# A second product in three parts: rounded high and low pieces in place of one float32 product

## What was changed

`W2` and the Gelu's result are each split into a part rounded to float32r and the rest, and `mm2` sums three float32r products (high x high, high x low, low x high) in PSUM. ScalarE makes the high part of each chunk with a copy (`a_high`), VectorE the low parts of chunks 3 and 7, GpSimd those of the other six (`a_low` on both). `W2` is loaded through a staging tile in the space of `H` and split once per layer at the start. For the space, `ht_hi` and `ht_lo` have two buffers by group instead of three by layer, and several tiles of the first layer share memory (`adj_i` with `kept`, `pt0` with `h0`, `zo` with `hn0`, `junk0` with `U0`), with waits for it. The lists of all engines are put in a new order.

```diff
...
-        w2 = sb("w2", [L, MC, D])
+        w2_hi = sb("w2_hi", [L, MC, D], F32R)
+        w2_lo = sb("w2_lo", [L, MC, D], F32R)
...
-        ht_hi = sb("ht_hi", [L, DC, G * P], F32R)
-        ht_lo = sb("ht_lo", [L, DC, G * P], F32R)
+        ht_hi = sb("ht_hi", [2, DC, G * P], F32R)
+        ht_lo = sb("ht_lo", [2, DC, G * P], F32R)
         A = sb("A", [3, G * P])
+        a_hi = sb("a_hi", [3, G * P], F32R)
+        a_lo = sb("a_lo", [3, G * P], F32R)
...
+        LOW_ON_VECTOR = [3, 7]
+        LOW_ON_GPSIMD = [m for m in range(MC) if m not in LOW_ON_VECTOR]
...
+            def a_low(k, l, m):
+                if not here(k):
+                    return
+                at, free = (l * MC + m) % 3, chunks_before(k, l, m)
+                pool.wait_ge(s["a_hi_made"], value(seq(k, l) * MC + m + 1))
+                if some(free):
+                    pool.wait_ge(s["mm2_made"], value(free))
+                pool.tensor_tensor(a_lo[:, at], A[:, at], a_hi[:, at].bitcast(F32), ALU.subtract).then_inc(s["a_lo_gpsimd"], 1)
...
+            def a_high(k, l, m):
+                if not here(k):
+                    return
+                c, at = seq(k, l) * MC + m, (l * MC + m) % 3
+                act.wait_ge(s["gelu_made"], value(c + 1))
+                act.activation(a_hi[:, at], A[:, at], ACT.Copy).then_inc(s["a_hi_made"], 1)
...
+            def a_low(k, l, m):
...
+                dve.wait_ge(s["a_hi_made"], value(seq(k, l) * MC + m + 1))
+                if some(free):
+                    dve.wait_ge(s["mm2_made"], value(free))
+                tt(a_lo[:, at], A[:, at], a_hi[:, at].bitcast(F32), ALU.subtract).then_inc(s["a_lo_vector"], 1)
...
             def mm2(k, l, m):
                 if not here(k):
                     return
-                c = seq(k, l) * MC + m
+                n, at = seq(k, l), (l * MC + m) % 3
                 if m == 0:
                     if peeled(k, 0):
-                        pe.wait_ge(s_w2[l], 16)
-                    if some(seq(k, l)):
-                        pe.wait_ge(s["y_made"], value(seq(k, l)))
-                pe.wait_ge(s["gelu_made"], value(c + 1))
-                for g in range(G):
-                    last = pe.matmul(ps_ff[g // 2][:, g % 2 * D:(g % 2 + 1) * D], A[:, (l * MC + m) % 3, g * P:(g + 1) * P], w2[:, l, m],
-                                     start=(m == 0 and g % 2 == 0), stop=(m == MC - 1 and g % 2 == 1), skip_group_check=True)
+                        pe.wait_ge(s["w2_split"], l + 1)
+                    if some(n):
+                        pe.wait_ge(s["y_made"], value(n))
+                if m in LOW_ON_VECTOR:
+                    pe.wait_ge(s["a_lo_vector"], value(n * len(LOW_ON_VECTOR) + LOW_ON_VECTOR.index(m) + 1))
+                else:
+                    pe.wait_ge(s["a_lo_gpsimd"], value(n * len(LOW_ON_GPSIMD) + LOW_ON_GPSIMD.index(m) + 1))
+                for g in range(G):
+                    out_g, cols = ps_ff[g // 2][:, g % 2 * D:(g % 2 + 1) * D], slice(g * P, (g + 1) * P)
+                    first, final = m == 0 and g % 2 == 0, m == MC - 1 and g % 2 == 1
+                    pe.matmul(out_g, a_hi[:, at, cols], w2_hi[:, l, m], start=first, stop=False, skip_group_check=True)
+                    pe.matmul(out_g, a_hi[:, at, cols], w2_lo[:, l, m], start=False, stop=False, skip_group_check=True)
+                    last = pe.matmul(out_g, a_lo[:, at, cols], w2_hi[:, l, m], start=False, stop=final, skip_group_check=True)
                 last.then_inc(s["mm2_made"], 1)
...
```

More of the change, by code:

```diff
@@ L80, in earlier, with before_last @@
     return 0 if peeled(k, 0) else seq(k - 1, l) + 1
+def before_last(k, l):
+    if isinstance(k, At):
+        return seq(k, l) - 1
+    at = L * k + (L + 1) * l - 1
+    return sum(L * kk + (L + 1) * ll < at for kk in range(NG) for ll in range(L))
 def ready(k, l):
@@ L160, in build_program @@
         wh_sb = sb("wh_sb", [G, D])
-        junk0 = sb("junk0", [G, D], BF16)
         U0 = sb("U0", [G, P])
+        junk0 = [U0[:, g].bitcast(BF16) for g in range(G)]
         kept = sb("kept", [G, P])
-        pt0 = sb("pt0", [G * P])
-        zo = sb("zo", [G, D])
+        adj_i = kept
+        pt0 = h0[:].rearrange("p c n -> p (c n)")
+        zo = hn0
         el = sb("el", [G, D])
@@ L302, in iteration @@
             def iteration(i):
-                load_adj(i + 3)
+                if peeled(i, -2):
+                    load_w2(1)
+                load_mask(i, 0)
+                park_mask(i + 1)
+                load_mask(i - 1, 1)
+                store_x1(i)
+                load_mask(i - 2, 2)
                 if peeled(i, -2):
                     load_w1(1)
-                store_x1(i + 1)
-                load_mask(i + 2, 0)
+                load_adj(i + 2)
                 if peeled(i, -2):
                     load_w1(2)
[L310 to L314, removed]
                 if peeled(i, -2):
                     load_w2(2)
-                load_mask(i, 2)
+                load_x(i + 2)
             schedule(iteration, sp)
@@ L372, in h_scale @@
                 pool.wait_ge(s["h_norm"], value(seq(k, l) + 1))
+                if peeled(k, 0) and l == 1:
+                    pool.wait_ge(s["w2_split"], L)
                 if some(k) and l < L - 1:
@@ L407, in y_bias @@
                     return
+                if peeled(k, 0) and l == 0:
+                    pool.wait_ge(s["w1_split"], L)
                 if not peeled(k, 0):
@@ L435, in iteration @@
                 h_bias(i + 2, 0, 0)
+                a_low(i + 2, 0, 4)
+                h_scale(i + 1, 1, 0)
                 h_bias(i + 2, 0, 1)
-                h_scale(i + 1, 1, 0)
-                y_coefs(i + 2, 0)
-                h_coefs(i, 2)
+                a_low(i + 2, 0, 5)
+                a_low(i + 2, 0, 6)
+                h_bias(i + 1, 1, 0)
+                h_scale(i + 1, 1, 1)
+                h_bias(i + 1, 1, 1)
                 y_scale(i - 1, 2, 0)
                 y_scale(i - 1, 2, 1)
-                h_scale(i + 1, 1, 1)
+                h_coefs(i, 2)
+                a_low(i + 1, 1, 0)
+                a_low(i + 1, 1, 1)
+                y_coefs(i + 2, 0)
+                y_bias(i - 1, 2, 0)
+                a_low(i + 1, 1, 2)
                 y_scale(i + 2, 0, 0)
-                y_bias(i - 1, 2, 0)
                 y_scale(i + 2, 0, 1)
@@ L447, in iteration @@
                 y_bias(i + 2, 0, 0)
-                h_bias(i + 1, 1, 0)
-                h_bias(i + 1, 1, 1)
+                a_low(i + 1, 1, 4)
+                y_bias(i + 2, 0, 1)
+                a_low(i + 1, 1, 5)
                 add_out(i - 1)
-                y_bias(i + 2, 0, 1)
+                a_low(i + 1, 1, 6)
                 h_coefs(i + 3, 0)
                 h_scale(i, 2, 0)
+                a_low(i, 2, 0)
                 h_scale(i, 2, 1)
+                a_low(i, 2, 1)
                 h_bias(i, 2, 0)
+                y_coefs(i + 1, 1)
+                a_low(i, 2, 2)
+                h_bias(i, 2, 1)
+                h_scale(i + 3, 0, 0)
+                y_scale(i + 1, 1, 0)
+                y_scale(i + 1, 1, 1)
+                y_bias(i + 1, 1, 0)
+                a_low(i, 2, 4)
+                a_low(i, 2, 5)
+                y_bias(i + 1, 1, 1)
+                a_low(i, 2, 6)
+                a_low(i + 3, 0, 0)
+                a_low(i + 3, 0, 1)
+                h_scale(i + 3, 0, 1)
+                r_coefs(i + 4)
+                a_low(i + 3, 0, 2)
             schedule(iteration, pool)
@@ L468, in w1_high, with w2_high @@
                 last.then_inc(s["w1_hi_made"], 1)
+            def w2_high(l):
+                act.wait_ge(s_w2[l], 16)
+                act.activation(w2_hi[:, l], w2_stage, ACT.Copy).then_inc(s["w2_hi_made"], 1)
             def gelu(k, l, m):
@@ L550, in ht_high @@
                 act.wait_ge(s["h_turned"], value(seq(k, l) * 2 + d + 1))
-                if some(earlier(k, l)):
-                    act.wait_ge(s["mm1_made"], value(earlier(k, l) * MC))
-                act.activation(ht_hi[:, l, d], ps_ht[:], ACT.Copy).then_inc(s["ht_hi_made"], 1)
+                if some(before_last(k, l)):
+                    act.wait_ge(s["mm1_made"], value(before_last(k, l) * MC))
+                act.activation(ht_hi[:, k % 2, d], ps_ht[:], ACT.Copy).then_inc(s["ht_hi_made"], 1)
             def h0_copy(k, half):
@@ L610, in iteration @@
             def iteration(i):
+                leaky(i - 2, 2)
+                a_high(i, 0, 0)
+                gelu(i, 0, 1)
+                a_high(i, 0, 1)
+                if peeled(i, -1):
+                    w2_high(2)
+                gelu(i, 0, 2)
+                exps(i - 2, 2)
+                a_high(i, 0, 2)
+                gelu(i, 0, 3)
+                p_copy(i - 2, 2)
+                a_high(i, 0, 3)
+                r_norm(i + 1)
+                gelu(i, 0, 4)
+                h_norm(i - 1, 1)
@@ L611, in iteration @@
+                gelu(i, 0, 5)
+                x0_norm(i + 2)
```

(199 more changed lines are left out.)

116 lines of the change are left out of this document (22 added, 94 removed).

## The program it belongs to

```python
def _L1_gnn_ref(node_features, adjacency_matrix, attn_w, attn_b, W1, b1, W2, b2, g1, beta1, g2, beta2):
    ...
    for l in range(attn_w.shape[0]):                 # 3 layers
        si = x @ attn_w[l, :d]
        sj = x @ attn_w[l, d:]
        ...
        attn = jax.nn.softmax(scores, axis=-1)
        agg = jnp.einsum('bij,bjd->bid', attn, x)
        h = layernorm(x + agg, g1[l], beta1[l])      # 256 features
        ff = jax.nn.gelu(h @ W1[l] + b1[l], approximate=False) @ W2[l] + b2[l]   # 256 -> 1024 -> 256
        x = layernorm(h + ff, g2[l], beta2[l])
    return x

h = jnp.maximum(_layernorm(x, axis=-1), 0.0)
x = x + _L0_gnn_ref(h, adj, L0_gnn_W, L0_gnn_a)
h = jnp.maximum(_layernorm(x, axis=-1), 0.0)
x = x + _L1_gnn_ref(h, adj, ...)
```

## Baseline

| | before |
|---|---|
| median time, us (3 runs, lowest to highest) | 3179.83 (3179.8 to 3186.57) |
| the profiled execution's own time / its span, us | 3182.12 / 3180.4 |
| granted TensorE clock, mean of the span | 0.978 |
| share of the chain that ended last: TensorE, issue, ScalarE | 92%, 3%, 2% |
| of this the lines of `mm2` (L993) and `mm1` (L977, L978, L979) | 40%; 11%, 11%, 11% |
| HBM traffic over the span | 27 GB/s |

### Its profile

One profiled execution on the slowest core, in us unless ns is written; L12 is line 12 of the kernel. 1 busy time (PEld: TensorE's weight loads), 2 busy tenths in 40 slices (PEclk: granted clock), 3 DMA queues, 4 the chain that ended last, 5 costly groups with the idle time before them and its releaser, 6 DMA issues.

```text
span 3180.4 us, 50020 instructions
## 1 busy us (share of the span) xinstructions
PE 3044.5 (96%) x14463; PEld 2586.5 (81%) x14560; DVE 1707.2 (54%) x7080; ACT 1950.0 (61%) x4064; POOL 1407.7 (44%) x1834
## 2 busy tenths in 40 slices
PE   5799999999999999999999999999999999999996
PEld 4678888888888888888888888888888888888884
DVE  4655555555555555555555555555555555554331
ACT  3566766665766666756565766666756566766542
POOL 0234543444543444544444543444543444544453
PEclk7899999999999999999999999999999999999998
DMA  5010110110110110110110110110110110110011
GB/s 157 23 34 14 31 31 24 31 29 10 31 31 25 31 30 9 31 31 24 31 29 10 31 31 25 31 30 10 31 31 24 30 31 9 31 28 10 11 16 13
DMA packets 96352, 88.84 MB, mean 28 GB/s; under 512 B 9120, under 2 KB 94368, under 8 KB 96032
## 3 DMA queue, kind: packets, MB, share of 16 engines
q1 hardware_dynamic: 79136, 68.32, 6.7%
q0 software_dynamic: 16896, 16.78, 4.0%
HBM read 47.34 MB, written 37.75 MB: 27 GB/s over the span
## 4 chain that ended last, share of the span: by engine, by line
PE 92%; issue 3%; ACT 2%; DVE 1%; POOL 1%; SPq 0%; DMA 0%; ACTq 0%; another core or an unknown queue 0%; POOLq 0%; DVEq 0%
PE ps_ff L993 40%; PE ps_mm L977 11%; PE ps_mm L978 11%; PE ps_mm L979 11%; PE ps_ag L1029 5%; PE ps L1082 4%; PE ps_ht L1043 2%; PE ps L1113 2%; PE ps_s L1017 1%; PE ps_s L1006 1%; PE ps L1057 1%; ACT X L487 1%; PE ps L1102 1%; PE ps L1092 0%; DVE junk L835 0%
## 5 line engine op out<-in xcount | busy, mean ns | idle before, releaser
L993 PE MATMUL ps_ff<-w,A 128*128 128x256 f32 x6144 | 1424.1, 381 | 26.0 <-issue 24.8
L993 PEld LDWEIGHTS ps_ff<-w,A 128*128 128x128 f32 x6144 | 1159.5, 191 | 190.1 <-issue 26.7
L480 ACT ACTIVATE A<-ps_mm,b_col 128x512 f32<-128x512 f32 x768 | 521.9, 689 | 704.7 <-PE ps_mm L979 438.7
L977 PE MATMUL ps_mm<-ht_hi,w_hi 128*128 128x512 f32 x1536 | 698.3, 455 | 2.1 <-DVE ht_lo L886 2.0
L978 PE MATMUL ps_mm<-ht_hi,w_lo 128*128 128x512 f32 x1536 | 608.1, 396 | 0.0
L979 PE MATMUL ps_mm<-ht_lo,w_hi 128*128 128x512 f32 x1536 | 606.9, 395 | 0.0
L886 DVE TENSOR_TENSOR ht_lo<-ps_ht,ht_hi 128x512 fp32r<-128x512 f32 x192 | 132.4, 690 | 615.4 <-ACT ht_hi L553 615.4
L979 PEld LDWEIGHTS ps_mm<-ht_lo,w_hi 128*128 128x128 f32 x1536 | 288.7, 188 | 69.9
L977 PEld LDWEIGHTS ps_mm<-ht_hi,w_hi 128*128 128x128 f32 x1536 | 290.3, 189 | 58.0 <-DVE ht_lo L886 3.2
L978 PEld LDWEIGHTS ps_mm<-ht_hi,w_lo 128*128 128x128 f32 x1536 | 290.8, 189 | 53.8
L341 POOL TENSOR_TENSOR st_y_ve<-st_y_mv,eps_col 128x4 f32<-128x4 f32 x96 | 19.5, 203 | 640.9 <-ACT H L487 484.1
(11 more groups left out here) (102 smaller groups left out, 4138.1 us busy)
## 6 DMA issues: line engine op xcount, KB each, us to landing
xr<-in_x SPq DMA_DIRECT2D x32, 512.0 KB, 4.2
out<-x SPq DMA_DIRECT2D x32, 512.0 KB, 3.7
out<-H POOLq DMA_DIRECT2D x32, 512.0 KB, 6.0
mask_in<-mask_park SPq DMA_DIRECT2D x96, 128.0 KB, 3.2
adj_sb<-in_adj SPq DMA_DIRECT2D x32, 256.0 KB, 3.5
mask_park<-mask_out SPq DMA_DIRECT2D x32, 128.0 KB, 3.9
w_stage<-in_L_gnn_W SPq DMA_DIRECT2D x3, 1024.0 KB, 4.9
w<-in_L_gnn_W SPq DMA_DIRECT2D x3, 1024.0 KB, 9.0
```

The costliest lines, as they stand in the source:

```text
L480: act.activation(A[:, (l * MC + m) % 3], ps_mm[m % 2][:], ACT.Gelu, bias=b1_col[:, l, m:m + 1]).then_inc(s["gelu_made"], 1)
L977: pe.matmul(ps_mm[m % 2][:], w1_hi[:, l, d, cols], ht_hi[:, l, d], start=(d == 0), stop=False)
L993: last = pe.matmul(ps_ff[g // 2][:, g % 2 * D:(g % 2 + 1) * D], A[:, (l * MC + m) % 3, g * P:(g + 1) * P], w2[:, l, m], start=(m == 0 and ...
```

## Timing with the edit

New time over old: 0.9329, so faster.

The changed kernel takes 2968.7 us (median, 2967.16 to 2970.36) against 3181.18 us before: a ratio of 0.9329, 95% interval 0.9313 to 0.9345, or 212.5 us less.

What follows compares the result with a forecast made beforehand. TensorE was taken to bound the kernel, busy 3044.5 of 3180.4 us; its demand falls to about 2840 us, plus 180 us idle gives 3020 us, range 2900 to 3190.

Steps and rivals of the forecast that it cites:

- The main cause, as forecast: TensorE, second product: a chunk takes 1.46 us instead of 1.73, removing about 205 us over 768 chunks.
- The term for one matmul: TensorE, second product: each one-record matmul of 256 columns takes 122 ns, twelve a chunk.
- The strongest rival: TensorE, second product: weight loads hold short matmuls at about 150 ns, time about 3270 us; chance of slower 0.20.
- Nothing of this is on the path by itself: ScalarE, GpSimd, VectorE: added copies and subtractions bring none of them to TensorE's demand of about 2840 us.
- The idle time: TensorE: waits on the longer chain of Gelu, copy and subtraction raise idle time from 136 to about 180 us.
- The added work: Copies add 450 us on ScalarE (to 2400); subtractions add 740 on GpSimd (to 2150) and 130 on VectorE.
- ScalarE is left little slack: ScalarE: at 2400 us busy, with chunks passing through in-order queues in 2.6 us instead of 0.69, little slack remains.

## Review

### Why the prediction was right, and where it was thin

**The main cause, as forecast: TensorE leaves the second product sooner.** Four float32 matmuls of 256 columns show as eight records of 216 ns, 1.73 us a chunk; the twelve float32r matmuls take 1.43 us. Over 768 chunks that is 230 us by the rows. TensorE's busy time fell by 222.3 us, its idle time rose by 9.4, and the time fell by 212.5, from 3181.18 to 2968.7 us where 3020 was forecast. Two runs tie this to the product: with the float32 product put back and all else left as changed, the kernel took 3260.24 us, 291.5 more; with only the product changed in the old kernel it took 3014.29 us, 167 less than before, at the same TensorE busy time as the changed kernel (2820.7 and 2822.2 us).

**The term for one matmul was mis-sized by a little.** The prediction took 122 ns, between half of the 512-column matmul's 233 and that plus a fixed cost; it was 119, nearly half. TensorE was busy for 2822 us where 2840 had been forecast.

**The strongest rival, short matmuls held up by their weight loads at 150 ns, did not come.** The distance was 119 ns; the loads' records lasted 188 to 189 ns on average, where those of the float32 product had lasted 191, and overlapped.

**"Nothing of this is on the path by itself" held as a sum, and partly by luck.** A kernel without the low parts, and with GpSimd's multiplications and additions for the residual cut short in the loop, took 2967.49 us against 2968.7: over the whole run, taking the subtractions and their place in the chain away gains nothing. But with the low parts alone left out the kernel took 3119.54 us, 151 more. GpSimd, relieved, then does its residual work in one series at the time of VectorE's node scores (products of each node's features with the attention weights), each score lasts 1.5 us instead of 0.42, and TensorE waits for the scores; with work that nobody reads put back in place of the low parts, 128 of the 151 us returned. The prediction had no term for such collisions. That the added work cost little hung on where the new order put it.

**The idle time was put at 180 us and is 145.** The prediction expected the longer chain of Gelu, copy and subtraction to add waits. In the old order idle time does come to about that, but from the short product alone: with it, and no added work at all, TensorE idles for 188.8 us. The changed kernel, whose new order the prediction gave no term, holds idle time at 145.3 us with the added work in place. All that the change has besides the short product is worth 46 us with that product, but it is no gain of its own: around the float32 product it costs 78 us (3260.24 against 3181.9 for the kernel before, timed beside it). That the order is what helps is argued, not shown by a run of its own.

**The added work was undersized.** GpSimd was put at 2150 us and is busy 2230, ScalarE at 2400 and is 2460, VectorE at 1840 (1707 + 130) and is 2056. Copies take 632 ns where 590 was read off an eviction from PSUM, and ScalarE reloads its function table 301 times instead of 249, at 1.28 us each. VectorE's 690 ns were read off a subtraction with one operand in PSUM; with both in SBUF the median is 694, but the mean is 954, because VectorE and GpSimd get in each other's way: 90 of the 192 lasted over 0.76 us, each of them while a GpSimd instruction was under way. The same holds up work that the change did not touch, and that is the larger part of what VectorE's sum lacked: the node scores are busy 96 us more, and the two instructions that read the adjacency matrix 62 us more.

**"ScalarE is left little slack" was truer than its 44 us of added idle time said.** With one of the three products taken out, and TensorE's busy time down by 258 us, the kernel took 2954.04 us, 14.7 less than the changed one. The change has used up nearly all that a shorter TensorE could give: in these lists the queues of the other engines stand 0.5% behind it.

### What to carry to other kernels

Price a split product by the distance between records on TensorE, not by their durations: three float32r matmuls of 256 columns at 119 ns beat two float32 records at 216. Where several engines work through fixed lists, a change of speed on any of them shifts what falls together, so price a step with its order, and test "off the path" by replacing the work with work nobody waits for as well as by removing it: leaving the low parts out, and nothing else, here cost 151 us. And before shortening the bounding engine again, take out a piece of its work and see whether the time follows; here 258 us of it brought 14.7.

### What the runs showed of the hardware

VectorE and GpSimd held each other up by about a whole instruction where VectorE read both operands from SBUF. In the kernel without low parts a node score, 0.42 us alone, lasted 1.48 us, the length of a GpSimd instruction, for as long as GpSimd's series lasted. In the changed kernel the subtraction into `a_lo`, with both operands in SBUF, lasted from 660 to 1865 ns; that into `ht_lo`, with one in PSUM, 657 at the least and 694 at the most, though a GpSimd instruction was under way beside 180 of the 192.

```profile
L981 DVE TENSOR_TENSOR ht_lo<-ps_ht,ht_hi x192: 657/691/694, 97.3 to 2922.9; 128x512 fp32r<-128x512 f32 x192
...
L990 DVE TENSOR_TENSOR a_lo<-A,a_hi x192: 660/694/1865, 114.5 to 2945.8; 128x512 fp32r<-128x512 f32 x192
...
L824 DVE TENSOR_SCALAR mask<-adj_sb x32: 418/1512/1522, 30.6 to 2624.8; 128x512 bf16<-128x512 int32 x32
```

(Lines of the changed kernel: shortest, median and longest duration in ns.) The Trainium skill, page "SBUF — State Buffer", section "Who interferes with whom", says: "A DVE instruction with two SBUF inputs contends with a GpSimd instruction that reads SBUF". The trace agrees, with 0.42 and 1.48 us. Two operands in SBUF are not the only case: `mask`, which reads one tensor from SBUF, has a median of 1512 ns in the changed kernel, where 29 of the 32 lasted long and each of those ran beside a GpSimd instruction, and of 427 ns in the kernel before.

A long wait of TensorE cost more than its length. After 6.18 us of idleness the granted clock was 0.50, and the first product's records, 0.23 us apart at full clock, followed each other at 0.42 us (1561.11 to 1561.53 in the kernel without low parts). The Trainium skill, page "TensorE: Matmul & The Clock Gate", section "Part 1: The HAM clock gate", has it that "the default state is throttled, and activity releases the throttle"; the stretch at 0.50 and the return to 1.00 from 1563 us agree.

The distance of float32r matmuls grew in step with their columns, 119 ns for 256 and 233 for 512; no fixed cost per matmul of more than some 5 ns shows (2 x 119 - 233).
